# Which engine looks over the entries of the last eight jobs: four go from ScalarE's check to VectorE's OR, and ScalarE's remaining checks stand in later slots

## The chip, the cores and the metric

The kernel runs as one program on all 8 cores of a Trainium2 chip, every core on its own eighth of the rows, with no exchange between cores. The metric is device time in microseconds (us) of the slowest core. Engines are called PE or TensorE (matrix multiply), VectorE (DVE), ScalarE (ACT), GpSimd (POOL) and SyncE (SP).

## The reference

Two graph attention layers over 8192 nodes with 64 features and a dense 8192 x 8192 adjacency matrix `adj` of int32, most of it zero:

```
h = relu(layernorm(x));  x = x + gat(h, adj, W0, a0)
h = relu(layernorm(x));  x = x + gat(h, adj, W1, a1)

gat:  Wh = h @ W;  s = Wh @ a1;  d = Wh @ a2
      e[i,j] = leaky_relu(s[i] + d[j], 0.2);  e = where(adj > 0, e, -9e15)
      elu(softmax(e, axis=1) @ Wh)
```

## The kernel before

**The idea.** exp(leaky_relu(s+d)) is one of two products of a row factor and a column factor, depending on whether s+d is above 0. So each adjacency byte tile is split into two masks (above zero, and the others), and the sums over j are products of masks with small tables, on TensorE. VectorE makes the masks with bit operations on bytes read as uint32, and ScalarE makes the comparison s+d > 0 as bytes (0 or 255).

**Tiles and jobs.** The part of the matrix that a core needs is cut into 128 jobs, numbered 0 to 127. A job is one tile of 128 x 4096 bytes, loaded by one DMA that GpSimd issues (L471) and that converts each int32 to one byte (fp8). The rows go in ten groups: seven of 16 jobs, then jobs 112 to 119, 120 to 123 and 124 to 127. For each job ScalarE compares (L637; L655 for those done ahead), VectorE makes the mask of what is above zero (`above`, L1202) and of the rest (`rest`, L1210), and TensorE multiplies both (L899, and L920 for the last group) into `acc`. Between jobs stand the steps of the group that was finished before: the sums are read (L1260), scaled (L1286), turned into quotients `v` (L1310, L1306), passed through the ELU's exponential on ScalarE (L689, L690), added to x (L1318, L1320), normalised for layer 1 (mean L1084, centre L1091, square on ScalarE L561, variance L1096 and L1097, inverse root on GpSimd L476, L1104), turned on TensorE (L842), rectified on ScalarE (L571), multiplied with the weights (L855), copied out by ScalarE (L591), and made into columns on VectorE (L1109 to L1117), factors (L600 on ScalarE, L1150) and tables. For the second layer, masks are made from the tiles kept (L672 on ScalarE, L1222 and L1227 on VectorE) and multiplied (L945, L970).

**The entries must be looked over.** The fast path only holds if all bytes of adj are zero or one fixed pattern. This is found in one of two ways, which share the jobs out at `CHECKED` (L107). For jobs below `CHECKED`, VectorE ORs the tile into one accumulated tile, `entries` (`gather`, L1192), which is looked at once by `odd_entries` (L1343 to L1346). From `CHECKED` on, ScalarE squares the bytes' distance to a middle value and sums it (`check_entries`, L684): one instruction over 4096 elements, followed by a read of the accumulator. GpSimd judges the sums at the very end (L497).

**What sets the order.** Each engine's program is written out by hand. Every engine walks through slots, one for each job (then two, 128 and 129, behind the jobs), and a slot has thirds 0, 1 and 2. Tables say in which slot and third a step stands: `STAGES` for the steps of a finished group, `COMPARES` and `MASKS` for layer 1, and `CHECKS` (L63) for ScalarE's checks, one place for each check except the last job's, which stands fixed near the end of the program. Within a third, ScalarE's check comes behind the other steps that are due there (L755 and L756). Engines run their programs in order and wait for each other by semaphores, so that whatever stands behind a check on ScalarE waits until it is done.

Of the kernel before, what the change touches and what calls it, by code (L numbers as in the profile page):

```python
# [59 lines left out]
UNITS_AT = tuple(16 * q + 16 + 13 for q in range(6))  # L60
UNITS_LATE = {121: 2, 122: 3, 124: 0, 125: 1, 126: 4}

CHECKS = ((119, 2), (120, 0), (122, 0), (122, 1), (124, 0), (125, 0), (126, 1))  # L63

LAST_SROW = 57
AHEAD_AT = (60, 62, 64, 71, 77, 91, 96, 108, 110)
# [18 lines left out]
def fast(nc, block, x, adj, w, out, fast_int, ident, wblk, out_ready, decided):  # L85
# [20 lines left out]
    PAIRED = first_job[SMALL + 1]  # L106
    CHECKED = JOBS - len(CHECKS) - 1  # L107
    LAST_CHUNK = MB + NG - 1
    with ExitStack() as ctx:
# [309 lines left out]
        def part_due(table, s, third):  # L419
            return table.index((s, third)) if (s, third) in table else None  # L420
# [126 lines left out]
        def _(act):  # L547
# [110 lines left out]
            def second_compare(p, blocks):  # L658
                q, at, _ = PARTS[p]
                if p == 0:  # L660
                    act.wait_ge(a2_ready, KEPT + EARLY)
                    act.wait_ge(srow_ready, srow_count(1, 0))
                elif 0 < q < SMALL:

                    act.wait_ge(unitsL, NB * q)
                elif q >= SMALL:

                    act.wait_ge(jobs_done, PAIRED)
                act.wait_ge(cols_copied, MB + q + 1)
                to = part_masks(p)[0]  # L670
                for b in blocks:
                    r = nc.scalar.activation(to[:, b], srow1[:], ACT.Relu, bias=bigd[1][:, at + b:at + b + 1], scale=BIG)  # L672
                r.then_inc(cL_ready, 1)

            def check_entries(s):

                if s == CHECKED:

                    act.wait_ge(c_ahead, len(AHEAD_AT))
                    act.wait_ge(c_ready, in_turn(PAIRED - 1))  # L680
                else:
                    act.wait_ge(entries_checked, s - CHECKED)
                act.wait_ge(*load_sem(s))
                nc.scalar.activation(checked, load_tile(s), ACT.Square, bias=middle[:], scale=SPREAD,  # L684
                                     accum_out=far[:, s - CHECKED:s - CHECKED + 1]).then_inc(entries_checked, 1)
# [49 lines left out]
            def stages(s, third):  # L735
# [17 lines left out]
                if (p := part_due(COMPARES, s, third)) is not None:  # L753
                    second_compare(p, range(PARTS[p][2]))
                if (n := part_due(CHECKS, s, third)) is not None:  # L755
                    check_entries(CHECKED + n)  # L756
# [1049 lines left out]
```

## Time and profile before

| what | us |
|---|---|
| median of 3 runs | 849.88 (849.17 to 851.88) |
| the profiled execution's own time | 855.27 |
| its span on the slowest core, core 0 | 853.0 |
| spans of the eight cores in it | 845.4 to 853.0 |
| busy, core 0: TensorE, VectorE, ScalarE, GpSimd | 650.7, 681.1, 721.4, 104.4 |

The span goes from the first to the last instruction of a core. Busy times are shares of that span. All times inside the trace are counted from the span's start, and those that are quoted are of core 0 unless another core is named. "Late by" means: later than the same instruction stands in this trace.

### The profile page before, as it was taken

How to read it: one execution, taken by the hardware profiler on the slowest of the kernel's cores; microseconds unless marked ns; L12 is line 12 of the kernel's file. 1: busy time of each engine (PE TensorE's matmuls, PEld its weight loads, DVE VectorE, ACT ScalarE, POOL GpSimd, SP SyncE). 2: the span in 40 equal slices, each digit the busy share in tenths (PEclk: the TensorE clock that was granted, in tenths of full speed). 3: DMA queues.
4: the chain of work that ended last, by engine and by line, in shares of the span. 5: the costliest groups of instructions: out<-in, count | busy, mean ns of one | idle time of the engine just before them, and what ended most of it. 6: DMA issues, size and time to landing. Idle time of an engine off the chain costs nothing. (4 is left out here: it accounts for less than half of the span.)

```text
span 853.0 us, 22048 instructions; the slowest of 8 cores (845.4 to 853.0 us)
## 1 busy us (share of the span) xinstructions
PE 650.7 (76%) x9606; PEld 632.7 (74%) x9606; DVE 681.1 (80%) x918; ACT 721.4 (85%) x853; POOL 104.4 (12%) x171
## 2 busy tenths in 40 slices
PE   1578887794988589885877759875897758777994
PEld 0478887784988589785877749875897758676994
DVE  3589879958898779867889589977898578979876
ACT  1499999779787979779998999869998599889764
POOL 4331000100111000010101001010011100020102
PEclk9999999998999889988999979999998879989898
DMA  9999999999999999999999999999999999999900
GB/s 147 84 85 86 86 86 87 86 87 82 80 86 85 85 85 86 86 87 84 87 86 87 85 86 84 87 85 87 86 87 86 86 85 86 84 86 86 79 10 17
DMA packets 19254, 71.05 MB, mean 83 GB/s; under 512 B 2128, under 2 KB 2512, under 8 KB 19024
## 3 DMA queue, kind: packets, MB, share of 16 engines
q0 software_dynamic: 18432, 67.12, 94.8%
q1 hardware_dynamic: 576, 2.36, 1.0%
q8 instruction: 78, 1.28, 0.6%
q14 instruction: 24, 0.20, 0.1%
q10 hardware_dynamic: 144, 0.10, 0.0%
HBM read 270.63 MB, written 0.26 MB: 318 GB/s over the span
## 5 line engine op out<-in xcount | busy, mean ns | idle before, releaser
L899 PE MATMUL acc<-G,a 128*128 128x130 f16 x7776 | 522.7, 230 | 107.5 <-DVE a L1210 103.5
L899 PEld LDWEIGHTS acc<-G,a 128*128 128x128 fp8e4 x7776 | 503.8, 103 | 117.7 <-DVE a L1210 104.8
L637 ACT ACTIVATE a<-srow,bigd 128x1024 uint8<-128x1024 f32 x448 | 475.4, 1142 | 25.7 <-PE acc L899 25.7
L1202 DVE TENSOR_TENSOR a<-ring,a 128x1024 uint32<-128x1024 uint32 x98 | 119.7, 1222 | 92.9 <-ACT a L637 74.9
L471 POOL DMA_DIRECT2D ring<-adj x105 | 56.9, 542 | 610.2 <-DVE a L1210 600.0
L1192 DVE TENSOR_TENSOR entries<-entries,ring 128x1024 uint32<-128x1024 uint32 x99 | 120.7, 1219 | 0.0
L1210 DVE TENSOR_TENSOR a<-ring,a 128x1024 uint32<-128x1024 uint32 x98 | 119.4, 1218 | 0.0
L945 PE MATMUL S<-late 128*128 128x130 f16 x384 | 50.5, 221 | 18.9 <-issue 18.9
L672 ACT ACTIVATE late<-srow,bigd 128x1024 uint8<-128x1024 f32 x56 | 59.5, 1138 | 0.0
L945 PEld LDWEIGHTS S<-late 128*128 128x128 fp8e4 x384 | 37.9, 99 | 20.0 <-issue 20.0
L945 PE MATMUL S<-late,kept 128*128 128x130 f16 x384 | 50.8, 222 | 0.0
L476 POOL TENSOR_TENSOR stats<-stats,mhalf 128x8 f32<-128x8 f32 (+2 forms) x18 | 30.4, 1692 | 121.3 <-DVE stats L1097 121.0
L655 ACT ACTIVATE kept<-kept,bigd 128x512 uint8<-128x512 f32 x72 | 45.0, 715 | 0.0
L842 PE MATMUL S<-ident,ex 128*128 128x128 f32 x63 | 12.5, 329 | 36.7 <-DVE ex L1104 34.8
L571 ACT ACTIVATE hT<-S 128x512 f32<-128x512 f32 (+2 forms) x17 | 9.6, 565 | 34.0 <-PE S L842 34.0
L945 PEld LDWEIGHTS S<-late,kept 128*128 128x128 fp8e4 x384 | 37.5, 98 | 0.0
L842 PEld LDWEIGHTS S<-ident,ex 128*128 128x128 f32 x63 | 8.2, 165 | 38.5 <-DVE ex L1104 36.1
L637 ACT ACTIVATE a<-kept,bigd 128x512 uint8<-128x512 f32 x56 | 35.0, 712 | 0.2 <-PE acc L899 0.2
L561 ACT ACTIVATE sq<-v 128x512 f32<-128x512 f32 (+2 forms) x18 | 10.5, 582 | 23.2 <-DVE v L1091 23.2
L855 PE MATMUL S<-wblk,hT 128*128 128x132 f32 x128 | 21.3, 314 | 6.7 <-ACT hT L571 5.4
L1202 DVE TENSOR_TENSOR a<-kept,a 128x1024 uint32<-128x1024 uint32 x16 | 19.5, 1221 | 7.2 <-ACT a L637 7.2
L1104 DVE TENSOR_TENSOR ex<-v,stats 128x512 f32<-128x512 f32 (+2 forms) x17 | 11.1, 651 | 17.4 <-POOL stats L476 17.4
(191 smaller groups left out, 665.3 us busy)
## 6 DMA issues: line engine op xcount, KB each, us to landing
ring<-adj POOLq DMA_DIRECT2D x105, 512.0 KB, 23.1
kept<-adj POOLq DMA_DIRECT2D x18, 512.0 KB, 52.9
late<-adj POOLq DMA_DIRECT2D x5, 512.0 KB, 92.6
xs<-x SPq DMA_DIRECT2D x1, 1792.0 KB, 14.7
xs<-x SPq DMA_DIRECT2D x1, 256.0 KB, 3.7
out<-ex SPq DMA_DIRECT2D x2, 128.0 KB, 2.9
wp<-weights ACTq DMA_DIRECT2D x1, 98.0 KB, 3.9
```

The costliest lines, as they stand in the source:

```text
L471: pool.dma_start(by_block(load_tile(n), g).bitcast(FP8), source, max_dma_last_dim=RUN).then_inc(semaphore, 16)
L476: nc.gpsimd.tensor_tensor(stats[:, 4, n], stats[:, 3, n], mhalf[:, n], ALU.pow).then_inc(rstd_ready, 1)
L637: r = nc.scalar.activation(to[:, b], srow_of(0, g)[:, 0:rows], ACT.Relu, bias=bigd[0][:, blocks * l + b:blocks * l + b + 1], scale=BIG)
L655: r = nc.scalar.activation(to[:, b], srow_last[:, at:at + rows], ACT.Relu, bias=bigd[0][:, j:j + 1], scale=BIG)
L672: r = nc.scalar.activation(to[:, b], srow1[:], ACT.Relu, bias=bigd[1][:, at + b:at + b + 1], scale=BIG)
L842: r = nc.tensor.transpose(S[0][:, n * P:(n + 1) * P], source[:, 2 * n:2 * n + 2].rearrange("p n f -> p (n f)"), ident[:])
L855: r = nc.tensor.matmul(to, hT[:, n * P:(n + 1) * P], wblk[:, layer, :], start=True, stop=True)
L899: r = nc.tensor.matmul(chunk(g, k), tile[:, n, b * P:(b + 1) * P].bitcast(FP8), G0[:, near_blocks * l + n, c].rearrange("p t e -> p (t e)" ...
L945: m = nc.tensor.matmul(S[u % 2][:, c * C2:(c + 1) * C2], masks[c][:, n, u * P:(u + 1) * P].bitcast(FP8), table(MB + q)[:, at % NB + n, c]. ...
L1192: tts(entries[:], entries[:], u32(load_tile(n)), ALU.bitwise_or).then_inc(or_done, 1)
L1202: tts(u32(to), u32(tile), u32(to), ALU.bitwise_and).then_inc(a1_ready, 1)
L1210: tts(u32(others(s)), u32(tile), u32(compared(s)), ALU.bitwise_xor).then_inc(a2_ready, 1)
```

## The change

One table changes:

```diff
-CHECKS = ((119, 2), (120, 0), (122, 0), (122, 1), (124, 0), (125, 0), (126, 1))
+CHECKS = ((126, 0), (126, 1), (127, 1))
```

`CHECKED` is the number of jobs less the length of this table less one. It was 120 and is now 124. Jobs 120 to 123 so go to VectorE's `gather`, which stands in slots 120 to 123 between thirds 1 and 2. Jobs 124 to 127 stay with ScalarE: before, jobs 124, 125 and 126 were checked in (124, 0), (125, 0) and (126, 1), now in (126, 0), (126, 1) and (127, 1); job 127's check stays where it was. The sums that GpSimd judges are 4 instead of 8. GpSimd's load of job 127 waits no more for the check of job 120. TensorE's and SyncE's programs are the same.

On VectorE in slots 122 and 123, before (group 7, rows of 4 blocks: mean and centre, variance, `rest` of job 122, normalise, `above` and `rest` of job 123):

```order
 L1085 TENSOR_SCALAR stats<-stats 128x4
 L1091 TENSOR_TENSOR v<-xs,stats 128x256
 L1096 TENSOR_REDUCE stats<-sq 128x4
 L1097 TENSOR_SCALAR stats<-stats 128x4
 L1210 TENSOR_TENSOR a<-kept 128x1024
 L1104 TENSOR_TENSOR ex<-v,stats 128x256
 L1202 TENSOR_TENSOR kept<-kept 128x16x64
 L1210 TENSOR_TENSOR a<-kept 128x1024
```

and the same stretch of VectorE's program now:

```order
 L1085 TENSOR_SCALAR stats<-stats 128x4
 L1091 TENSOR_TENSOR v<-xs,stats 128x256
 L1192 TENSOR_TENSOR entries<-entries,kept 128x1024
 L1096 TENSOR_REDUCE stats<-sq 128x4
 L1097 TENSOR_SCALAR stats<-stats 128x4
 L1210 TENSOR_TENSOR a<-kept 128x1024
 L1104 TENSOR_TENSOR ex<-v,stats 128x256
 L1202 TENSOR_TENSOR kept<-kept 128x16x64
 L1192 TENSOR_TENSOR entries<-entries,kept 128x1024
 L1210 TENSOR_TENSOR a<-kept 128x1024
```

Job 122's OR stands between the centre and the variance of group 7, and job 123's between `above` and `rest` of that job. In slots 120 and 121 the OR stands directly ahead of `rest`, behind the two masks for layer 1.

On ScalarE from slot 125 to slot 127, before (comparison for layer 1; exponentials, square, rectify and copy of group 8, rows of 2 blocks, with the checks L684 of jobs 125 and 126 among them):

```order
 L672 ACTIVATE a<-srow,bigd 128x1024 x4
 L684 ACTIVATE kept,far<-ring,middle 128x4096
 L689 ACTIVATE ex<-v 128x128
 L690 ACTIVATE ex<-ex 128x128
 L561 ACTIVATE sq<-v 128x128
 L684 ACTIVATE kept,far<-ring,middle 128x4096
 L571 ACTIVATE hT,hsum<-S 128x128
 L591 COPY whc<-S 128x2x66
```

and the same stretch of ScalarE's program now:

```order
 L672 ACTIVATE a<-srow,bigd 128x1024 x4
 L689 ACTIVATE ex<-v 128x128
 L690 ACTIVATE ex<-ex 128x128
 L684 ACTIVATE kept,far<-ring,middle 128x4096
 L561 ACTIVATE sq<-v 128x128
 L684 ACTIVATE kept,far<-ring,middle 128x4096 x2
 L571 ACTIVATE hT,hsum<-S 128x128
 L591 COPY whc<-S 128x2x66
```

The check ahead of the exponentials is gone; one stands between the exponentials and the square, and two between the square and the rectify.

## Rows read from the trace of the kernel before

**Rows 1.** The page's busy times: engine, busy us, share of the span, instructions
```profile
PE 650.7 (76%) x9606; PEld 632.7 (74%) x9606; DVE 681.1 (80%) x918; ACT 721.4 (85%) x853; POOL 104.4 (12%) x171
```

**Rows 2.** Waits from 776 us to the end: who for whom, us in total, times, longest
```profile
DVE fcol L1150 <- issue: 1.9, 2, 1.5
...
DVE xs L1320 <- ACT ex L690: 1.8, 2, 1.2
DVE ex L1104 <- POOL stats L476: 1.5, 2, 0.9
...
DVE stats L1096 <- ACT sq L561: 0.9, 2, 0.5
DVE bigd L1109 <- ACT whc L591: 0.8, 1, 0.8
```

**Rows 3.** VectorE's timeline, a pair of slot 119: start, us, instruction
```profile
773.31 1.22 DVE L1192 TENSOR_TENSOR entries<-entries,ring 128x1024 uint32<-128x1024 uint32 x1
774.45 1.24 DVE L1165 TENSOR_TENSOR late<-R,late 128x1040 f16<-128x1040 f32 x1
```

**Rows 4.** ScalarE's timeline, the first two checks
```profile
781.24 3.69 ACT L684 ACTIVATE kept<-ring,middle 128x4096 uint8<-128x4096 uint8 x1
...
785.06 3.71 ACT L684 ACTIVATE kept<-ring,middle 128x4096 uint8<-128x4096 uint8 x1
```

**Rows 5.** ScalarE's timeline, group 8 in slots 125 to 127, with idle time ahead and releaser
```profile
815.28 0.30 ACT L689 ACTIVATE ex<-v 128x128 f32<-128x128 f32 x1
815.61 0.31 ACT L690 ACTIVATE ex<-ex 128x128 f32<-128x128 f32 x1
817.20 0.31 ACT L561 ACTIVATE sq<-v 128x128 f32<-128x128 f32 x1 [1.28 <-DVE v L1091]
817.42 3.69 ACT L684 ACTIVATE kept<-ring,middle 128x4096 uint8<-128x4096 uint8 x1
...
821.16 0.28 ACT L571 ACTIVATE hT<-S 128x128 f32<-128x128 f32 x1
...
823.26 0.27 ACT L591 COPY whc<-S 128x132 f32<-128x132 f32 x1 [1.73 <-PE S L855]
```

**Rows 6.** VectorE's timeline, slots 126 to 129
```profile
813.17 0.29 DVE L1306 TENSOR_TENSOR v<-whc,small 128x128 f32<-128x128 f32 x1
...
816.02 0.29 DVE L1320 SCALAR_TENSOR_TENSOR xs<-ex,sq 128x128 f32<-128x128 f32 x1 [1.23 <-ACT ex L690]
...
816.88 0.29 DVE L1091 TENSOR_TENSOR v<-xs,stats 128x128 f32<-128x128 f32 x1
...
824.26 0.16 DVE L1109 TENSOR_SCALAR bigd<-whc 128x2 f32<-128x2 f32 x1
...
827.67 0.61 DVE L1278 SCALAR_TENSOR_TENSOR R<-acc,ab,R 128x130 f32<-128x130 f32 x2
```

**Rows 7.** TensorE's timeline: behind its longest gap, and the end of group 8
```profile
789.73 0.27 PE L970 MATMUL acc<-late 128*128 128x130 f16 x1 [4.21 <-issue]
...
822.79 0.44 PE L855 MATMUL S<-wblk,hT 128*128 128x132 f32 x2
...
826.13 0.73 PE L920 MATMUL acc<-G,a 128*128 128x130 f16 x10
```

**Rows 8.** Stretches behind that gap: length, busy times, granted clock (PEclk), DMA
```profile
789.80:794.40 4.60, 4.60 (x39) 4.54 (x40) 3.98 (x8) 4.06 (x4) 0.00 (x0) 0.50 1.04 85
794.60:798.00 3.40, 3.40 (x62) 3.40 (x60) 2.44 (x5) 3.36 (x2) 2.99 (x3) 1.00 0.62 63
```

**Rows 9.** Core 7: a shorter gap of TensorE, and a stretch behind it
```profile
776.76 0.23 PE L899 MATMUL acc<-G,kept 128*128 128x130 f16 x1 [2.02 <-DVE a L1210]
...
778.00:782.00 4.00, 4.00 (x47) 4.00 (x46) 3.74 (x9) 3.97 (x3) 0.00 (x0) 0.62 1.07 89
```

**Rows 10.** Core 2, VectorE: `above` of job 126, and who ended its wait
```profile
812.49 1.23 DVE L1202 TENSOR_TENSOR kept<-ring,kept 128x1024 uint32<-128x1024 uint32 x1 [0.42 <-DMA ring<-adj]
```

## The prediction

> **What bounds the kernel now.** I read the busy times of the page first. ScalarE is busy 85% of the span and VectorE 80% [rows 1]. These are shares of the whole span, and the change touches only slots 119 to 127, from about 776 us on. So I went next to the waits from there to the end, then to the timelines of ScalarE, VectorE and TensorE, to see in each wait which engine comes last.
>
> In this stretch the engines hand one chain back and forth. Up to 824 us the timelines show VectorE with small gaps, which are the longest wait of each row in [rows 2]: 0.5 us for the square of group 7, 0.9 for GpSimd's root, 0.8 for ScalarE's copy, 1.5 ahead of the factors (L1150, whose input ScalarE writes behind a check), and 1.2 for the exponentials of group 8. Two of these five have a check as their cause. The exponentials start at 815.28, without idle time ahead of them since a check stands there, though their input L1306 was complete at 813.46 [rows 5, 6]. The factors are the other. Those 2.7 us are what ScalarE's checks cost VectorE now.
>
> **What the change removes and adds.** *A check* holds ScalarE for 3.74 us from its start to the next instruction's (817.42 to 821.16), and for 3.82 where another check follows (781.24 to 785.06) [rows 4, 5]. *An OR* holds VectorE for 1.14 us, its start to the next start (773.31 to 774.45) [rows 3]. So ScalarE is rid of about 15 us over slots 119 to 124, and VectorE gets 4 x 1.14 = 4.6 us.
>
> *The ORs, step by step.* The ones of jobs 120 and 121 stand ahead of `rest`, with no wait there that could cover them: VectorE is 2.3 us late behind them. The third stands exactly where VectorE waited 0.5 us for the square, which ScalarE, with no check in hand, does in that time: 0.5 is covered. The 0.9 for GpSimd's root are not, since the root hangs on the variance, which is as late as VectorE itself. The 0.8 for the copy and the 1.5 ahead of the factors are both taken up: the first since TensorE is only about 2 us late there, the second since job 124's check no longer stands ahead of the factors. So at the factors of group 7 VectorE is late by 4.6 - 0.5 - 0.8 - 1.5 = 1.8 us, and so are the quotients of group 8. TensorE, which waits for VectorE's masks, is late by the same 1.8 at group 8.
>
> *The exponentials of group 8.* Their input comes at 813.46 + 1.8 = 815.3. ScalarE is free, and starts them at 815.3, as before. VectorE arrives at the sum (L1320) 1.8 late and finds no wait where it had 1.2: it is only 1.8 - 1.2 = 0.6 late, so that the centre (L1091) is done at 816.88 + 0.29 + 0.6 = 817.8.
>
> *The checks in their new places.* This is where I see the price. ScalarE runs in order. From 815.3 it does the two exponentials (0.55 until the next may start), job 124's check (3.74) to 819.6, the square (0.22, from 817.20 to 817.42 before), at 819.8 job 125's check (3.82), at 823.6 job 126's (3.74), and only at 827.4 the rectify L571, which stood at 821.16 [rows 5]. The square waits 1.8 us for a check though its input is there at 817.8, and the rectify stands behind two more. It is 6.2 us late. Its own input, the turn on TensorE, is there much earlier: the rectify started 821.16 - 817.20 = 4.0 us behind the square before, with a root and a normalise between, so it could start by 819.6 + 4.0 = 823.6 now.
>
> *What waits for the rectify.* TensorE's product with the weights, L855 at 822.79, came 1.2 us later than the rectify allowed (821.16 + 0.28 for the instruction, + about 0.2 for its accumulator's read and the way to TensorE, 821.6), since TensorE was busy with job 126 till then. Now TensorE arrives at 822.79 + 1.8 = 824.6 and stands until 821.6 + 6.2 = 827.8: a gap of 3.2 us, and L855 is 5.0 late. Behind it in TensorE's program stand all of job 127's products (which end at 826.13 + 0.73 = 826.9 before [rows 7], now 831.9). The copy L591 is 5.0 late and ends at 828.5; VectorE's columns L1109 started at 824.26, 0.7 us behind the end of the copy then, and start at 828.5: late by 4.3 us [rows 6]. The factors, the table and the last sums follow from there with short steps and short waits, L1278 at 827.67 + 4.3 = 832.0, just when job 127's products end. From there to the end of the span I find no wait of more than 1 us between VectorE and ScalarE that is not one of the chain itself (exponentials, square, root, turn, rectify of group 9), so nothing takes it back: +4.3 us.
>
> *TensorE's clock.* Behind its gap of 4.21 us [rows 7] TensorE ran at 0.50 of the full clock, the lower level, 1.2 GHz, for 4.60 us, 39 matmuls in that time against 62 in 3.40 us at full clock [rows 8]. At the full pace of 3.40 / 62 = 0.055 us those 39 take 2.1 us, so the stretch cost 4.6 - 2.1 = 2.5 us. On core 7 a gap of 2.02 us was followed by a stretch with a mean clock of 0.62 too [rows 9]. My gap of 3.2 us lies between those two, so I expect a fall behind it. What it costs is bounded by 0 (the clock stays) and 2.5. Part of the low stretch may lie in the gap itself, and on L1278 only what falls within job 127's products counts. I take the middle, 1.2 us.
>
> *Other edits.* GpSimd's shorter judgement (L497) is one instruction as before. The load of job 127 no longer waits for the check of job 120, but in GpSimd's order both last loads stand behind group 7's root, which hangs on the variance and is 2.9 us late (two ORs, 2.3, plus the third's 1.1, less 0.5). So the last two loads land up to 2.9 us later. On core 2 job 126's `above` already waited 0.42 us for its load [rows 10]; VectorE is 1.8 us late there, so at worst 0.42 + 2.9 - 1.8 = 1.5 us of new wait. It lies ahead of the sum and the centre of group 8, where ScalarE's check covers 1.8 us: nothing, in the sum. Job 127's is covered by the wait for the rectify.
>
> **The sum.** 4.3 + 1.2 = 5.5 us. On the profiled execution, 855.27 + 5.5 = 860.8; the median of the runs shown is 5.4 us below that execution, and the change acts on both alike: 849.88 + 5.5 = **855.4 us**, slower by 0.6%.
>
> **The rivals.**
>
> *The clock stays up, or the gap is shorter.* Same mechanism, without the 1.2: +4.3 gives 854.2. I count it with the forecast, whose own range is 852.8 to 857.3 (+2.9 to +7.4: from a gap that is cut by 1.4 us to the whole 2.5 and a late load), chance 0.74.
>
> *The relief wins.* ScalarE is the busiest engine [rows 1], and four checks leave it where two of VectorE's waits hang on a check. If the two late checks did not stand in the way of group 8, the four ORs would cost 1.8, less 1.2 for the exponentials: +0.6 us, 850.5, within what can be told from no change. If GpSimd's root came earlier too, the 0.9 would be taken up, giving -0.3. If VectorE's ORs were covered altogether, the two check-bound waits would be the gain: -2.7 us, 847.2. The point from which it decides is plain: the rectify must be ready by TensorE's arrival at 824.6 instead of 827.8, so ScalarE would have to be 3.2 us quicker through three checks. Against it stands that a check took 3.69 to 3.71 us in every row shown. Chance 0.16, of which 0.05 faster. The Trainium skill, in Perfetto Trace Analysis, section Identifying the Most-Contended Engine, says to take the engine with the highest occupancy as the one to optimise first. By that rule this change, which unloads the 85% engine onto the 80% one, ends faster, near the 847.2 above; I give it little, since the row is an average over the whole span and the order at group 8 is what counts.
>
> *A second collapse.* The ORs of jobs 120 and 121 also lengthen TensorE's wait for those jobs' masks, by 1.1 us ahead of job 120's products, and with the gap at the rectify the clock could be low in two stretches of slots 120 to 129. Twice the 2.5 us of the low stretch on top of 4.3, less some that lies beside waits: +8 to +9, about 858.5. For it: a gap of 2.02 us was enough on core 7 [rows 9]. Against it: behind job 120's products stands the gap of 4.21 us [rows 7], in which a delay of up to that much goes under. Chance 0.10.
>
> **How the numbers follow.** A measurement of this kernel can tell a difference of about 0.3%, 2.5 us, from no change: that is 847.3 to 852.4. The forecast's case lies wholly above; the relief's lies below 852.4. So faster 0.05, same 0.13 (0.11 of the relief and 0.02 of medians that scatter by 1 to 2 us), slower 0.82. For 8 in 10 I need the forecast's range and a little of both neighbours: 852.2 to 858.0.
>
> **What the changed profile would show.** Checks L684: four in all, one between L690 and L561 of group 8, then two back to back, and L571 starting right behind the second's accumulator read, with no idle time. TensorE idle about 3 us ahead of L855 in slot 127, released by ScalarE's L571 (before there was none), and a granted clock below 1.00 in the microseconds behind it. VectorE idle some 2.5 us ahead of L1109, released by the copy L591. L1150 of group 7 and L1320 of group 8 without their waits of 1.5 and 1.2 us. VectorE idle 1 to 2 us ahead of L1096 of group 8, released by L561, which itself has no idle time ahead of it where it had 1.28. I would be wrong if L571 of group 8 is not late against L561 by two checks, if TensorE gets to L855 later than 827 on the old scale by its own work, so that the checks are hidden, or if the tail behind L1109 takes back part of the lateness.

## The result, and the profile after

The changed kernel is slower: 856.14 us (854.74 to 862.44) against 850.57 (849.17 to 852.65), medians of 6 runs each, ratio 1.0071 with a 95% interval of 1.0051 to 1.0091, so +6.0 us (4.3 to 7.7). The forecast was +5.5. Run again beside other kernels, the same file gave 1.0067 (1.0046 to 1.0087).

The profile is of the run of 862.44 us, the longest of the six. Its page's first line shows the exchange against [rows 1]: ScalarE is busy 14 us less, VectorE 4 more.

```profile
PE 652.5 (76%) x9606; PEld 634.9 (74%) x9606; DVE 685.5 (80%) x922; ACT 707.0 (82%) x845; POOL 104.1 (12%) x171
```

The waits of its slowest core, core 6, from 776 us on (who for whom, us in total, times, longest):

```profile
PE acc L970 <- issue: 4.2, 1, 4.2
...
PE S L855 <- ACT hT L571: 3.1, 1, 3.1
...
DVE bigd L1109 <- ACT whc L591: 2.8, 1, 2.8
...
DVE R L1278 <- PE acc L920: 2.1, 1, 2.1
...
DVE stats L1096 <- ACT sq L561: 1.4, 2, 1.0
...
DVE xs L1320 <- ACT ex L690: 0.5, 1, 0.5
...
DVE fcol L1150 <- issue: 0.4, 1, 0.4
```

Against [rows 2]: the waits of 1.5 us ahead of the factors and of 1.2 ahead of the sum of group 8 are gone (the 0.4 and 0.5 left are those of later groups). In their place stand four that were not there: TensorE 3.1 us for the rectify, VectorE 2.8 for the copy, 2.1 for job 127's products and 1.0 for the square of group 8 (of the 1.4 in the row; the other 0.4 was there before). The 2.1 is there only where the clock is low: on core 1, further down, it is gone.

ScalarE's timeline on that core, the stretch of [rows 5]:

```profile
815.64 0.31 ACT L689 ACTIVATE ex<-v 128x128 f32<-128x128 f32 x1 [1.87 <-DVE v L1306]
815.98 0.31 ACT L690 ACTIVATE ex<-ex 128x128 f32<-128x128 f32 x1
816.20 3.69 ACT L684 ACTIVATE kept<-ring,middle 128x4096 uint8<-128x4096 uint8 x1
...
819.89 0.29 ACT L561 ACTIVATE sq<-v 128x128 f32<-128x128 f32 x1
820.09 3.69 ACT L684 ACTIVATE kept<-ring,middle 128x4096 uint8<-128x4096 uint8 x1
...
823.91 3.71 ACT L684 ACTIVATE kept<-ring,middle 128x4096 uint8<-128x4096 uint8 x1
...
827.62 0.25 ACT L571 ACTIVATE hT<-S 128x128 f32<-128x128 f32 x1
...
828.88 0.27 ACT L591 COPY whc<-S 128x132 f32<-128x132 f32 x1 [0.91 <-PE S L855]
```

From the exponentials to the rectify there is no idle time: 827.62 - 815.64 = 12.0 us, where it was 821.16 - 815.28 = 5.9.

VectorE on the same core, for [rows 6], with the third OR ahead:

```profile
796.37 0.42 DVE L1091 TENSOR_TENSOR v<-xs,stats 128x256 f32<-128x256 f32 x1
796.71 1.22 DVE L1192 TENSOR_TENSOR entries<-entries,kept 128x1024 uint32<-128x1024 uint32 x1
797.85 0.41 DVE L1096 TENSOR_REDUCE stats<-sq 128x4 f32<-128x256 f32 x1
...
815.26 0.29 DVE L1306 TENSOR_TENSOR v<-whc,small 128x128 f32<-128x128 f32 x1
...
816.92 0.29 DVE L1320 SCALAR_TENSOR_TENSOR xs<-ex,sq 128x128 f32<-128x128 f32 x1
...
820.22 0.28 DVE L1096 TENSOR_REDUCE stats<-sq 128x2 f32<-128x128 f32 x1 [1.02 <-ACT sq L561]
...
829.18 0.17 DVE L1109 TENSOR_SCALAR bigd<-whc 128x2 f32<-128x2 f32 x1 [2.83 <-ACT whc L591]
...
835.12 0.61 DVE L1278 SCALAR_TENSOR_TENSOR R<-acc,ab,R 128x130 f32<-128x130 f32 x2 [2.09 <-PE acc L920]
```

TensorE's gap, and the clock around it (windows: length, busy times, granted clock), first core 6, then core 1, the one core of this execution whose clock stayed up:

```profile
828.06 0.78 PE L855 MATMUL S<-wblk,hT 128*128 128x132 f32 x2 [3.11 <-ACT hT L571]
```
```profile
828.60:834.00 5.40, 5.40 (x52) 5.36 (x50) 2.43 (x10) 3.25 (x6) 0.00 (x0) 0.50 0.01 3
834.40:840.00 5.60, 5.17 (x80) 4.78 (x77) 3.64 (x14) 1.20 (x4) 0.00 (x0) 1.00 0.01 3
```
```profile
815.28 0.46 PE L855 MATMUL S<-wblk,hT 128*128 128x132 f32 x2 [3.12 <-ACT hT L571]
```
```profile
815.80:821.20 5.40, 5.40 (x94) 5.39 (x91) 3.90 (x16) 3.24 (x6) 0.00 (x0) 1.00 0.02 5
```

The same gap on both; behind it core 6 runs 52 matmuls in 5.4 us at 0.50, the lower level of 1.2 GHz, core 1 94 at 1.00.

**A measure that leaves the rest out.** What differs ahead of slot 120 from one execution to the next shifts everything behind it. So I count on each core from the start of the first mask for layer 1 in slot 120 (L1222, 777.87 us on core 0 before) to the end of VectorE's last instruction, and call it the tail. It is a difference between executions that were profiled one at a time, so it does not come with an interval; what it scatters by is seen in the kernel before, profiled twice. Each later point is given in us behind that start:

| | L1306 of group 8 | rectify L571 | L855 (gap) | L1278 | tail, mean (8 cores) |
|---|---|---|---|---|---|
| before, core 0 | 35.3 | 43.3 | 44.9 (0) | 49.8 | 70.3 (69.7 to 71.0) |
| before, second profile, core 0 | 35.8 | 43.8 | 45.5 (0) | 50.3 | 71.0 (70.1 to 71.3) |
| changed, clock low behind the gap (7 cores) | 36.7 | 49.0 | 49.5 (3.1) | 55.0 to 56.5 | 76.2 (75.7 to 77.2) |
| changed, clock up (core 1) | 36.7 | 49.0 | 49.5 (3.1) | 53.7 | 74.3 |
| changed, second profile | 36.7 | 49.0 | 49.5 (3.1) | 53.7 to 56.6 | 75.9 (74.3 to 77.2) |

Before: 70.6 over both profiles. Changed: 75.9. That is 5.3 us, inside the interval of the times. Tails below are compared with these two.

### The profile page after: what moved, and what is told of

The parts are those of the page before. It is cut to its first block, busy times and chain, and to the rows that moved or that the text cites. A ratio compares the mean times of both kernels' runs of the same rounds, so it can differ in the third digit from the quotient of the medians.

```text
span 860.2 us, 22039 instructions; the slowest of 8 cores (844.4 to 860.2 us)
## 1 busy us (share of the span) xinstructions
PE 652.5 (76%) x9606; PEld 634.9 (74%) x9606; DVE 685.5 (80%) x922; ACT 707.0 (82%) x845; POOL 104.1 (12%) x171
## 4 chain that ended last, share of the span: by engine, by line
ACT 32%; DVE 21%; PE 20%; DMA 14%; issue 10%; POOL 3%; DVEq 0%; ACTq 0%; SPq 0%
ACT a L637 20%; PE acc L899 15%; DMA ring<-adj 12%; DVE a L1210 6%; ACT late L672 4%; DVE a L1202 4%; ACT kept L655 3%; POOL stats L476 2%; DVE entries L1192 2%; DVE R L1260 2%; PE S L945 2%; DMA xs<-x 2%; ACT kept L684 1%; PE S L842 1%; PE S L866 1%
## 5 line engine op out<-in xcount | busy, mean ns | idle before, releaser
L1192 DVE TENSOR_TENSOR entries<-entries,ring 128x1024 uint32<-128x1024 uint32 x101 | 123.1, 1218 | 0.0
L842 PE MATMUL S<-ident,ex 128*128 128x128 f32 x63 | 13.5, 348 | 38.6 <-DVE ex L1104 36.7
L571 ACT ACTIVATE hT<-S 128x512 f32<-128x512 f32 (+2 forms) x17 | 9.6, 562 | 39.0 <-PE S L842 39.0
L855 PE MATMUL S<-wblk,hT 128*128 128x132 f32 x128 | 20.6, 307 | 9.8 <-ACT hT L571 8.5
L855 PEld LDWEIGHTS S<-wblk,hT 128*128 128x128 f32 x128 | 17.7, 210 | 11.0 <-ACT hT L571 8.1
L866 PE MATMUL S<-ident,scol 128*128 128x128 f32 x144 | 21.1, 308 | 5.7 <-DVE late L1247 3.2
```

The lines of the kernel that those rows point to most:

```text
L842: r = nc.tensor.transpose(S[0][:, n * P:(n + 1) * P], source[:, 2 * n:2 * n + 2].rearrange("p n f -> p (n f)"), ident[:])
L855: r = nc.tensor.matmul(to, hT[:, n * P:(n + 1) * P], wblk[:, layer, :], start=True, stop=True)
L1192: tts(entries[:], entries[:], u32(load_tile(n)), ALU.bitwise_or).then_inc(or_done, 1)
```

## The experiments

All ratios are to the kernel before, run beside each on the same chip; the tails of before come from the two profiles above and not from beside each run. The diffs are to the changed kernel unless said otherwise.

**The ORs alone.**

```diff
-CHECKS = ((126, 0), (126, 1), (127, 1))
+CHECKS = ((124, 0), (125, 0), (126, 1))
```

> The four ORs of the change, but ScalarE's checks of jobs 124, 125 and 126 at their old places (124, 0), (125, 0), (126, 1). The tail is counted on each core from the first of the two masks for layer 1 (L1222) in slot 120 to the end of the last instruction of VectorE: 70.3 us before, 76.0 in the changed kernel, means over the cores. Theory (late checks): the rectify is no longer late by two checks, L855 of group 8 has no gap, and only what the ORs leave uncovered remains: tail 72.0 to 72.8, the time 2.2 us above before (ratio 1.002 to 1.003). Rival (the ORs are the cost, 4.6 us of VectorE that nothing covers): tail 75 or more, ratio 1.005 or more. Rival (clock alone): no gap, so no fall behind it, tail 74.

Ratio 1.0003 (0.9984 to 1.0022), lower than the 1.002 to 1.003 that was expected, which its interval just reaches. The tail is 72.2 us on every core, as expected, with no gap at L855 and the rectify at 45.1. So the ORs with the checks where they were cost 1.6 us in the tail, not 4.6, and about a third of the whole. Even the 1.2 us ahead of the sum of group 8 stays in this kernel, since a check again stands ahead of the exponentials.

**The late checks alone.**

```diff
-CHECKS = ((126, 0), (126, 1), (127, 1))
+CHECKS = ((119, 2), (120, 0), (122, 0), (122, 1), (126, 0), (126, 1), (127, 1))
```

> The checks of jobs 124, 125 and 126 in the late places of the change, the checks of jobs 120 to 123 kept on ScalarE at their old places, no OR added. Theory: VectorE reaches the quotients of group 8 some 2 us earlier than before since no check stands ahead of the factors, so that the block of exponentials, check, square, two checks (12.4 us in the changed kernel) ends only 2.3 us later than before: rectify 45.5 behind the tail's start (43.0 before, 49.0 changed), TensorE's gap at L855 about 1.5 us, too short for a sure fall of the clock; tail 71.1, time +0.8 us, ratio 1.000 to 1.003. Rival (the late checks are a fixed cost of 3 us and more): tail 73.5 or more. Rival (the ORs are the whole cost): tail 70.3, no gap.

Ratio 1.0026 (1.0001 to 1.0050). Tail 73.5 (71.9 to 75.1): my number was too low by 2.4, and 73.5 is the number of the rival with a fixed cost. L1306 came at 34.1 in the mean, 1.1 us earlier than before (35.2) instead of 2, the rectify at 46.1 to 46.8 instead of 45.5, and TensorE's gap was 2.2 to 3.2 us instead of 1.5. Behind it the clock fell on seven of the eight cores; the eighth has 71.9. So the place of the checks costs by itself, without any OR: 2.9 us in the mean, more than the ORs do. The one core whose clock stayed up puts some 1.3 of that on ScalarE's order (one core, against a mean whose cores lie 1.5 us apart), no more than the ORs' 1.6; the rest came with the clock. Nor is the cost fixed: in the changed kernel, where the ORs make the block begin later (L1306 at 36.7), the rectify is at 49.0 and the tail 74.3 with the clock up. There 3.7 us are lost, more than 1.6 and 1.3 together. It is the two parts of the change together that make it dear.

**One check less in the block, the same ORs.**

```diff
-CHECKS = ((126, 0), (126, 1), (127, 1))
+CHECKS = ((124, 0), (126, 0), (126, 1))
```

> The changed kernel with one check moved: job 124's back to (124, 0); jobs 125 and 126 in (126, 0) and (126, 1), so one check between exponentials and square and one between square and rectify. Theory: one check less in ScalarE's block makes the rectify 3.2 us earlier, TensorE arrives before it, no gap and no fall of the clock; a wait of 0.5 us comes back ahead of the factors of group 7. Tail 72.6, ratio 1.002 to 1.004. Rival (a check ahead of the square is already too much, whatever comes behind): tail 74 or more.

Ratio 1.0003 (0.9983 to 1.0023), tail 72.1 on every core, rectify 45.6, no gap. The tail was expected at 72.6, and the rival's 74 or more did not come. A check between exponentials and square holds the square as in the changed kernel (41.7 against 41.3 there), and it costs nothing that can be seen against the ORs alone (72.2). What makes TensorE stand is the second check between square and rectify, the third of the block. ScalarE's timeline on core 0, to hold against the changed kernel's:

```profile
818.32 3.69 ACT L684 ACTIVATE kept<-ring,middle 128x4096 uint8<-128x4096 uint8 x1
...
822.21 3.69 ACT L684 ACTIVATE kept<-ring,middle 128x4096 uint8<-128x4096 uint8 x1
...
825.90 0.25 ACT L571 ACTIVATE hT<-S 128x128 f32<-128x128 f32 x1
```

**A quarter of each check** (three quarters of the elements of jobs 124, 125 and 126 are left out of the check).

```diff
+                n = TILE if s == JOBS - 1 else TILE // 4
-                nc.scalar.activation(checked, load_tile(s), ACT.Square, bias=middle[:], scale=SPREAD,
+                nc.scalar.activation(checked[:, 0:n], load_tile(s)[:, 0:n], ACT.Square, bias=middle[:], scale=SPREAD,
                                      accum_out=far[:, s - CHECKED:s - CHECKED + 1]).then_inc(entries_checked, 1)
```

> The changed kernel with the three late checks over a quarter of each tile (1024 of 4096 elements; three quarters of jobs 124, 125 and 126 are not looked at), at the same places; job 127's check is whole. Theory: a check then takes about 1.2 instead of 3.7 us, ScalarE's block ends before TensorE arrives, no gap at L855, and what is left is what the ORs leave uncovered: tail 72.0 (70.3 before, 76.0 changed), ratio 1.002. Rival (four ORs on VectorE are the cost): tail 75 or more. Rival (a check's place delays by its presence, such as a table or an accumulator's read, not by its length): tail 75 or more.

ScalarE's timeline on core 0 (lines are one higher in this file, so that L685 is the check):

```profile
807.60 1.13 ACT L685 ACTIVATE kept<-ring,middle 128x1024 uint8<-128x1024 uint8 x1
...
809.50 0.31 ACT L561 ACTIVATE sq<-v 128x128 f32<-128x128 f32 x1 [0.67 <-DVE v L1092]
...
810.97 1.15 ACT L685 ACTIVATE kept<-ring,middle 128x1024 uint8<-128x1024 uint8 x1
...
814.50 0.28 ACT L571 ACTIVATE hT<-S 128x128 f32<-128x128 f32 x1 [2.28 <-PE S L843]
```

Same places, same number of instructions, a third of the length: now ScalarE waits, 0.7 us for the input of the square and 2.3 us for TensorE's turn. No gap at L855, tail 70.9 to 71.0 on every core, 0.3 above before. It is the length of the checks on ScalarE that does the harm. What is left of all four ORs is 0.3 us, less than the 1.7 that I wrote for this run and near the 0.6 that the forecast gave to the rival of relief. It is a net figure: L1306 is 1.4 us late as in the changed kernel (36.7 against 35.2), and the wait of up to 1.2 us for the exponentials, which the kernel before has, is gone. The times gave 0.9986 (0.9970 to 1.0002), 1.2 us below before, where the tail shows 0.3 above; their interval ends just short of that, and what the rest of 1.5 us would be stays open.

**Half of the ORs.**

```diff
-CHECKS = ((126, 0), (126, 1), (127, 1))
+CHECKS = ((122, 0), (122, 1), (126, 0), (126, 1), (127, 1))
```

> Half of the ORs: jobs 120 and 121 on VectorE, jobs 122 and 123 checked in (122, 0) and (122, 1) as before, jobs 124 to 126 in the late places. Theory: the quotients of group 8 come about 1.8 us earlier than in the changed kernel, the rest of the block is the same length: rectify 47.2 behind the tail's start (49.0 changed), gap at L855 about 2.2 us, behind which the clock falls on some cores; tail 72.7 without a fall, 73 to 75 with it, ratio 1.003 to 1.006. Rival (fixed cost of the late checks): tail as in the changed kernel, 76.

Ratio 1.0047 (1.0028 to 1.0066). Rectify 47.4, gap 2.3 us, tail 72.7 to 72.8 on the six cores whose clock stayed up and 74.3 to 74.4 on the two where it fell. Both clocks in one execution, behind the same gap and the same instructions, put the price of the fall at 1.6 us. The windows behind the gap, core 2 and then core 0:

```profile
815.90:821.00 5.10, 5.10 (x86) 5.08 (x86) 3.41 (x14) 3.29 (x6) 0.00 (x0) 1.00 0.02 5
```
```profile
817.20:822.20 5.00, 5.00 (x61) 4.99 (x61) 2.42 (x10) 3.29 (x6) 0.00 (x0) 0.66 0.02 5
```

**The third check behind the rectify.**

```diff
-CHECKS = ((126, 0), (126, 1), (127, 1))
+CHECKS = ((126, 0), (126, 1), (127, 2))
```

> The changed kernel with job 126's check one third later, in (127, 2): behind the rectify and the copy of group 8 instead of ahead of them. TensorE's gap at L855 goes (rectify at about 45.3 behind the tail's start, L855 at 46.4), but the check now stands ahead of the factors of group 8, which come out as late as in the changed kernel (L1150 at 51.4 there). Theory (late by ScalarE's order, plus a fall of TensorE's clock behind its gap): the order's part stays, the clock's part goes: tail 74.3 on every core, as on the one core of the changed kernel whose clock stayed up, against the mean of 76.0; ratio to before 1.004 to 1.006. Rival (the gap of TensorE is itself the cost): tail 72.5. Rival (clock of no weight): tail 76.0, and the changed kernel's spread over cores has another cause.

Ratio 1.0063 (1.0040 to 1.0086), and the tail is 76.2 (75.5 to 77.0): wrong by 1.9. Up to L1278 all is as I wrote: L855 at 46.2 without a gap, VectorE waiting 3.0 us ahead of L1150 instead (3.4 and 3.6 on two cores), L1278 at 53.7. But TensorE, no longer held, was through with its work early and stood at the next place where the chain is late, the turn of group 9. Core 4: its gap there, the clock behind it, and VectorE's wait for TensorE near the end:

```profile
837.12 0.48 PE L842 MATMUL S<-ident,v 128*128 128x128 f32 x1 [3.40 <-DVE v L1091]
```
```profile
837.60:843.60 6.00, 5.59 (x41) 5.55 (x42) 5.12 (x13) 4.37 (x7) 1.07 (x1) 0.50 0.01 3
843.80:847.00 3.20, 3.20 (x54) 3.20 (x52) 0.60 (x4) 1.63 (x3) 1.73 (x7) 1.00 0.00 0
```
```profile
847.44 0.23 DVE L1184 COPY csum<-S 128x64 f32<-128x64 f32 x1 [3.01 <-PE S L879]
```

The gap had moved, and with it the fall of the clock, on all eight cores, now just ahead of the stretch in which TensorE is what the end waits for (ScalarE's and VectorE's last sums): VectorE's last wait here is 3.01 us, and 0.23 on core 1 of the changed kernel. The rival in which the gap at L855 is itself the cost (72.5) fails. The number of the other, a clock of no weight (76.0), was hit, but its reason does not hold: the tail goes with the clock from core to core. On cores 0, 3 and 5 the low stretch was the shorter one (mean granted clock 0.83 over the 10 us from 56 us behind the tail's start) and the tail is 75.5 to 75.7; on the other five the mean is 0.66 and the tail 76.5 to 77.0.

**Filler matmuls in the gap.**

```diff
+                if m == MB + 8:
+                    for _ in range(17):
+                        nc.tensor.matmul(S[1][:, 0:P], ident[:], ident[:], start=True, stop=True)
                 pe.wait_ge(hT_ready, m + 1)
```

> The changed kernel with 17 extra matmuls (identity times identity, 128 columns of f32, into the scratch bank that L855 overwrites) ahead of TensorE's wait for the rectify of group 8; nothing reads them. They fill most of the gap of 3.1 us and change no dependency. Theory (a part of the loss, about 1.6 us on 13 of 16 cores seen, is TensorE's clock behind the gap): L855 stays at 49.5 behind the tail's start, the clock stays at 1.00 behind it, L1278 at 53.7 on all eight cores, tail 74.3 on all, against the mean of 75.9; ratio to before 1.004 to 1.006. Rival (slower matmuls there have another cause, as the load or a bank): tails as before, 75.3 to 77.2 on most cores.

Ratio 1.0051 (1.0029 to 1.0072). Core 6, from within the filler, and behind L855:

```profile
824.70:828.00 3.30, 3.30 (x51) 3.29 (x50) 1.08 (x5) 1.08 (x6) 0.00 (x0) 1.00 0.02 5
828.60:834.00 5.40, 5.28 (x87) 5.09 (x84) 4.39 (x18) 2.46 (x5) 0.00 (x0) 1.00 0.01 3
```

The clock is at 1.00 behind the gap on all eight cores. The filler took 4.0 us, more than the gap of 3.1, so L855 came 0.6 us late (50.0), L1278 at 54.2, and the tail is 74.8 on seven cores; less what the filler overran it is about the 74.3 that was expected, and the rival's 75.3 to 77.2 did not come on these seven. On core 0 it is 76.2, where L855 came at 51.4 after a low clock some 25 us earlier. Work that computes nothing thus gave back about 1 us of 5.3 in the tail (75.0 in the mean against 75.9); 1.6 at the right length is an estimate from 75.9 - 74.3, and no run shows it. The times cannot tell it from the changed kernel: 1.0051 against 1.0067 and 1.0071, with intervals that overlap.

**A version meant to beat both,** as a diff to the kernel before:

```diff
-CHECKS = ((119, 2), (120, 0), (122, 0), (122, 1), (124, 0), (125, 0), (126, 1))
+CHECKS = ((119, 2), (120, 0), (122, 0), (122, 1), (124, 1), (126, 0), (126, 1))
-CLOSE = (3, 3, 3, 4, 7, 7, 8, 9, 9, 10, 10, 10, 13, 13, 13, 13, 15)
+CLOSE = (3, 3, 3, 4, 7, 7, 8, 9, 9, 10, 10, 10, 13, 13, 13, 14, 15)
```

The second pair of lines lets a step of group 7 on ScalarE, the cast of its table (L611), stand one third later.

> A version meant to beat both: no OR added, seven checks; job 124's behind the factors of group 7 instead of ahead of them (with the cast of the table's high part one third later), job 125's behind the exponentials of group 8, job 126's behind the square as before. Theory: the waits of VectorE of 1.5 us ahead of L1150 and 1.2 ahead of L1320 go, the square is 1 us late against its input but earlier than before, the rectify is ready (42.2 behind the tail's start) before TensorE arrives, no gap at L855; TensorE then sets the pace. Tail 69.3, 1 us below before, ratio 0.998 to 1.000. Rival (any check behind the exponentials costs): tail above 70.3.

> The version with the checks in the gaps once more, to narrow its ratio to the kernel before (0.9987, 0.9971 to 1.0003, in its first runs). Tail 69.8 against 70.6 before (means over two executions): ratio 0.999, and 0.998 to 1.000 within reach. A ratio above 1.000 would say that its gain of 0.8 us in the tail is given back or too small to count.

ScalarE on core 4 of the first of the two runs:

```profile
796.00 3.69 ACT L684 ACTIVATE kept<-ring,middle 128x4096 uint8<-128x4096 uint8 x1
...
799.69 0.62 ACT L611 CAST xs<-R 128x520 f16<-128x520 f32 x1
...
806.07 0.31 ACT L689 ACTIVATE ex<-v 128x128 f32<-128x128 f32 x1 [1.60 <-DVE v L1306]
...
810.52 3.69 ACT L684 ACTIVATE kept<-ring,middle 128x4096 uint8<-128x4096 uint8 x1
...
814.21 0.26 ACT L571 ACTIVATE hT<-S 128x128 f32<-128x128 f32 x1
```

The exponentials wait for nothing but their input, and the tails are 69.8 and 69.9 (68.9 to 70.6), 0.8 us below before's 70.6, where 69.3 was expected. The times cannot tell: 0.9987 (0.9971 to 1.0003) and 0.9996 (0.9977 to 1.0015). It is as fast as the kernel before, and not shown to be faster.

**The ORs with the checks in those gaps.** The second line of the last diff, with `CHECKS = ((124, 1), (126, 0), (126, 1))`.

> The four ORs of the change, with the checks where the run with checks in the gaps has them: job 124's behind the factors of group 7, job 125's behind the exponentials of group 8, job 126's behind the square. Theory (ORs cost what VectorE has no wait for; one check between exponentials and square is hidden where only one more follows): rectify 45.2 behind the tail's start, no gap at L855, tail 71.5 to 72.2, ratio 1.001 to 1.003. Rival (late checks cost in any case): tail 74 or more.

Ratio 1.0024 (1.0008 to 1.0039), tail 72.2 to 72.3 on every core, rectify 45.7, no gap: the tail of the ORs alone, whose ratio was 1.0003. Equal tails thus came with ratios 0.002 apart, which is how far the times can tell such kernels.

**The kernel before under its own name** shows what identical kernels differ by.

> The kernel before, once more under its own name, for a second execution's profile and for what two identical kernels differ by. Ratio 1.000 within its interval. Tail (from the first mask for layer 1 in slot 120 to VectorE's end) between 69.7 and 71.0 us on every core, mean 70.3, as in its first profile; if the tail of the kernel before spreads wider than that (above 71.5), the differences of 1 to 2 us between tails of other kernels are no finding.

Ratio 0.9993 (0.9974 to 1.0012); tail 71.0 (70.1 to 71.3). Its mean is 0.7 above that of the first profile, and its cores spread over 1.5 us across the two executions (69.7 to 71.3), so 0.3 of the quarter checks and 0.8 of the gaps version are small beside it, the 1.6 of the ORs is 1.2 to 1.9, and 5.3 stands clear. Late loads may be a part of the spread: behind slot 120 VectorE waits 0.2 to 1.4 us for a tile on 10 of before's 16 cores, and on none of the changed kernel's.

**The changed kernel again.**

> The changed kernel once more, for the spread of its tail. Theory: everything up to L855 of group 8 repeats to 0.1 us on all cores (rectify 49.0, L855 49.5 behind the tail's start, gap 3.1 us), then cores divide by whether the clock fell: 74.3 where it stayed up, 75.6 to 77.2 where it fell, and it falls on at least 5 of 8. Rival (the 76.0 of the first profile was a chance of that execution): tails elsewhere, below 74. Ratio 1.005 to 1.009.

Ratio 1.0067 (1.0046 to 1.0087), everything up to L855 within 0.1 us of the first profile on all cores, tail 75.9: 74.3 on the two cores whose clock stayed up, 76.0 to 77.2 on the six where it fell.

## Why the prediction was right, and which term was off

*ScalarE's block.* Right. The forecast had exponentials, check, square, two checks and rectify from 815.3 to 827.4, 12.1 us; it took 12.0. The quarter checks show that the length does it, and the kernel with one check less that it takes the third check of the block to make TensorE stand.

*What waits for the rectify.* Right in kind and nearly in size: TensorE's gap 3.2 forecast, 3.1 measured; VectorE's wait ahead of L1109 about 2.5, measured 2.5 to 2.8.

*The ORs.* Too dear. I had VectorE 1.8 us late at L1306 (35.3 + 1.8 = 37.1); it stands at 36.7, 1.4 late against the core that the forecast was worked out on, and also 1.4 against the mean of before's 16 cores in both profiles (35.2, from 34.4 to 35.9). The waits that I let the ORs fill are counted from the end of the instruction before, but an instruction that needs not wait starts about 0.1 us before that end (796.71 + 1.22 = 797.93 against 797.85 above). Three waits were filled, each worth about 0.1 more than its idle time: 0.48, 0.82 and 1.46 us of idle time gave back 0.56, 0.90 and 1.55. That makes about 0.25 of the 0.4; the fourth OR added 1.02 instead of 1.14 to VectorE's lateness, and rounding 4 x 1.14 up to 4.6 is the rest (core 0 before against core 6 of the changed kernel).

*The path behind.* It came out at +4.3 in the forecast. The cores whose clock stayed up have 74.3 against 70.6: +3.7. The term was 0.6 too large, for the most part the ORs' 0.4.

*The clock.* Forecast 1.2, a middle between 0 and 2.5. It fell on 13 of 16 cores in two executions, and these had 1.4 to 2.9 us more tail than 74.3; the mean over all 16 is 75.9 - 74.3 = 1.6. The term was 0.4 too small, and the bound of 2.5 was passed on four cores (2.7 to 2.9). That a middle taken between 0 and 2.5 lay so near was luck, since the forecast had no row of a gap of this size. That it is the clock, and not something beside it, is shown by the filler. But the forecast took the fall for a thing of that gap alone. With the third check behind the rectify the gap at L855 went, a new one of 3.4 us appeared at the next late hand-over, and the clock fell there.

*The sum.* 3.7 + 1.6 = 5.3 in the tail against 4.3 + 1.2 = 5.5, and 6.0 (4.3 to 7.7) by the times. Two errors of opposite sign helped. The 0.7 between tail and time is within the interval; its cause stays open.

*The late loads.* The forecast let them land up to 2.9 us later and priced that at nothing. No VectorE mask in the changed kernel's tail waited for a load, on any core of both profiles, so the worst case of 1.5 us did not arise at all.

*The rivals.* The relief did come where the forecast put it, in that both check-bound waits went, and the point from which it decides was rightly named: with a block at least 3.2 us quicker TensorE no longer stands. Both the kernel with one check less (rectify 3.4 us earlier) and the quarter checks show that. But only the quarter checks also come near the rival's +0.6 (0.3). With one check less the tail is 1.5 above before: the square is still held for 1.0 us, and 0.3 of the wait ahead of the factors comes back.

ScalarE's busy share fell from 85% to 82% and the time rose. The Trainium skill, in Perfetto Trace Analysis, section Identifying the Most-Contended Engine, says to take the engine with the highest occupancy as the one to optimise first; as a guide for this one change the trace does not agree with it. Which instruction stands ahead of which decided.

The second collapse came as a clock and not as a price. Job 120's products waited 1.96 us instead of 0.8, and behind that gap the clock fell on 6 of 16 cores in the two profiles. The delay went under in the gap of 4.2 us behind them, which on these six cores was 2.6: L1306 came at 36.7 on all sixteen.

## What to carry to other kernels

Work that nobody waits for, on an engine that runs in order, costs by what stands behind it: lay it where the next instruction has slack longer than the work itself, and count how many such pieces stand between two hand-overs of the chain. When a hand-over gets late, ask where TensorE will then stand still, since a gap of two to three us can be paid a second time by its clock, and moving the work that opens one gap can open the next. A wait that added work fills gives back its idle time plus the overlap of back-to-back instructions.

## What the runs showed of the hardware

How often the clock fell behind a gap of TensorE, on programs that differ only in where checks and ORs stand: 6 of 16 cores behind a gap of 2.0 us (changed kernel twice, ahead of job 120's products), and ahead of L855 or the turn of group 9 2 of 8 cores behind a gap of 2.3 us (half of the ORs), 7 of 8 behind 2.2 to 3.2 (late checks alone), 13 of 16 behind 3.1 (changed kernel, twice), 8 of 8 behind 3.4 (third check behind the rectify). The length alone does not decide: among the late checks alone, the clock fell behind gaps of 2.2 us and stayed up behind one of 2.4. I had expected a gap of a given length to have one outcome. Cores of one execution with the same gap, to 0.1 us, differ in it, and one kernel's tail then takes a few separate values: in the changed kernel 74.3 on three cores of 16, 75.7 to 76.0 on nine and 77.0 to 77.2 on four. Matmuls that write what nobody reads, run through the gap, kept the clock at 1.00 on all eight cores.
